# An attention block: the first two row blocks of wo are loaded through ScalarE's queue

## The chip, the cores and the metric

The kernel runs on the 8 cores of one Trainium2 chip. Each core works on one of the 8 images by itself; nothing is exchanged. The time is device microseconds of the slowest core. Before the change it is 273.74 us, the median of 3 runs (273.73 to 273.75).

## The reference

For one image, with x of shape (2048, 512), all in fp32:

```python
q = x @ wq + bq            # 2048 x 64
k = x @ wk + bk            # 2048 x 64
v = x @ wv + bv            # 2048 x 512
energy = einsum('nr,mr->nm', q, k)
attn = softmax(energy, axis=-1)
out = (attn @ v) @ wo + bo
return out + x
```

## The kernel before

The two projections wv and wo are multiplied with each other first, W = wv @ wo, so that each key row of x is multiplied by W once and the output projection vanishes. To keep fp32 precision every operand is split: a "high" part is the operand cast to fp32r, a "low" part is the operand minus its high part, and each product is three matmuls (high x high, high x low, low x high). ScalarE makes most of the high parts and VectorE the low ones.

The program is written engine by engine, and each engine runs its list in the order in which it stands; semaphores are the only ties. What the change touches lies in the first 18 us, the making of W:

- SyncE's queue (L359 on) issues all loads. wvT and wo have 512 rows each, loaded in four row blocks k of 128 rows. For k = 0 and 1 (SPLIT_ROWS = 2) the order is wo's block (L373, 256 KB), the head of wvT's block (its first 256 columns, L374, 128 KB), the tail of wvT's block (L375, 128 KB). For k = 2 and 3 it is wvT's block (L377) and wo's block (L378). Then come the weights of k and q (L379), the first chunk of the transposed x in two halves (L382), three small biases, the other chunks (L365) and x itself (L391). All weights land in parts of the buffer `ring`.
- ScalarE (L438 on) waits for each block in turn and casts it to fp32r in `v_hi`: wo's block 0 (L443), wvT's tail 0 (L445), wo's block 1, tail 1, then blocks 2 and 3 (L448, L450), the weights of k and q (L452) and the first x chunk (L463). One semaphore stands for each load.
- VectorE casts wvT's heads of blocks 0 and 1 (L619), and subtracts for all low parts (L621, L613), later for the first x chunk (L636).
- TensorE first runs 17 warm-up matmuls (L1105) on a constant tile. Then, for row blocks 0 and 1, it works in two halves: tiles 0 and 1 of W need the head of wvT's block (L1117, L1124, L1128, two matmuls each), tiles 2 and 3 its tail (the same lines again). Blocks 2 and 3 need all of their block (L942 to L944). That makes 4 x 12 = 48 matmuls into the four banks `o_ps`. After them comes the projection of the first half chunk to k and q (into `kq_ps`), which waits for the low part of the x chunk, and then the values of the first tiles (`o_ps` from `w_hi`).

After that the scores, the exponentials and the weighted sums of four groups of 512 queries run, with TensorE busy nearly all the time.

Of the kernel before, what the change touches and what calls it, by code (L numbers as in the profile page):

```python
# [28 lines left out]
def attention_block(nc, x, xT, wkq, bkq_dram, wvT, bv, wo, bo, out):  # L29
# [7 lines left out]
    P = 128  # L37
# [30 lines left out]
    SPLIT_ROWS = 2  # L68
# [15 lines left out]
             (10, 8), (9, 11), (12, 10), (11, 13), (14, 12), (13, 15), (15, 14)]  # L84
    PAIR_AFTER = {(2 * i + j, 3): 4 * i + 2 * j for i in range(4) for j in range(2)}
    PAIR_ENDS = {(i + 1, 0): t for (i, _), t in PAIR_AFTER.items()}
    BETWEEN = 12

# [9 lines left out]
    with ExitStack() as ctx:  # L98
# [6 lines left out]
        def sem(name):  # L105
            return ctx.enter_context(nc.semaphore(name))
# [58 lines left out]
        w_in = ring[:, 0:2 * KT, :]  # L165
# [25 lines left out]
        def xt_src(c):  # L191

            if c % SLOTS == 0:
                return xt_in[:, :, :]
            at = NT + (c - 1) * TPX if c < EARLY else 2 * KT + (c - EARLY) * TPX
            return ring[:, at:at + TPX, :].rearrange("p a (b n) -> p (a b) n", n=XC)
# [16 lines left out]
        s_wo_in = [sem(f"s_wo_in{k}") for k in range(KT)]  # L213
# [116 lines left out]
        def frees(u):  # L330
            return KT + TPU // 2 + min(u, LAST - 1) * FINISHED
# [4 lines left out]
        def joins(u):  # L336
            return rests(u) + (TPU if u == LAST else 0)
# [14 lines left out]
        def unit_tile(c, j):  # L352
            return xnat[:, c % 2 * TPU + j, :]
# [5 lines left out]
        @block.sync  # L359
        def _(sp):  # L360
            def load_xT(c):

                if c >= SLOTS:
                    sp.wait_ge(s_xt_lo, 2 * (c - SLOTS) + 2)
                sp.dma_start(xt_src(c), xT_v[c]).then_inc(s_xt_in[c % SLOTS], 16)  # L365

            def xnat_unit(c):
                return xnat[:, c % 2 * TPU:(c % 2 + 1) * TPU, :]


            for k in range(SPLIT_ROWS):
                rows = slice(k * P, (k + 1) * P)
                sp.dma_start(w_in[:, 2 * k + 1, :], wo[rows, :]).then_inc(s_wo_in[k], 16)  # L373
                sp.dma_start(w_in[:, 2 * k, 0:HEAD], wvT[rows, 0:HEAD]).then_inc(s_wv_head[k], 16)  # L374
                sp.dma_start(w_in[:, 2 * k, HEAD:D], wvT[rows, HEAD:D]).then_inc(s_wv_in[k], 16)  # L375
            for k in range(SPLIT_ROWS, KT):
                sp.dma_start(w_in[:, 2 * k, :], wvT[k * P:(k + 1) * P, :]).then_inc(s_wv_in[k], 16)  # L377
                sp.dma_start(w_in[:, 2 * k + 1, :], wo[k * P:(k + 1) * P, :]).then_inc(s_wo_in[k], 16)  # L378
            sp.dma_start(wkq_in, wkq.rearrange("(t p) r -> p t r", p=P)).then_inc(s_wkq_in, 16)  # L379
            for h in range(2):  # L380
                ks = slice(h * KH, (h + 1) * KH)
                sp.dma_start(xt_src(0)[:, ks, :], xT_v[0, :, ks, :]).then_inc(s_xt_head if h == 0 else s_xt_in[0], 16)  # L382
            load_xT(1)
            sp.dma_start(bkq[:, :], bkq_dram.rearrange("(r a) -> r a", a=1)).then_inc(s_bkq_in, 16)
            sp.dma_start(bv_col[:, :], bv).then_inc(s_b_in, 16)
            sp.dma_start(bo_row, bo.rearrange("(a n) -> a n", a=1)).then_inc(s_b_in, 16)
            for c in range(2, NX):
                load_xT(c)

            for c in range(2):  # L390
                sp.dma_start(xnat_unit(c), x_v[c]).then_inc(s_x_in[c], 16)  # L391


            for c in range(LAST):
                sp.wait_ge(s_o_free, frees(c + 1))
                sp.wait_ge(s_joined, joins(c + 1))
                sp.dma_start(out_v[c], xnat_unit(c)).then_inc(s_stored[c], 16)
                if c + 2 < NU:
                    sp.wait_ge(s_stored[c], 16)
                    sp.dma_start(xnat_unit(c + 2), x_v[c + 2]).then_inc(s_x_in[c + 2], 16)  # L400

            for j in range(TPU - 1):
                sp.wait_ge(s_o_free, frees(LAST) + j + 1)
                sp.dma_start(out_v[LAST, :, j, :], unit_tile(LAST, j)).then_inc(s_stored[LAST], 16)
            for h in range(2):
                sp.wait_ge(s_o_free, frees(LAST) + TPU + 2 * h)
                sp.dma_start(out_v[LAST, :, TPU - 1, halves[h]],
                             unit_tile(LAST, TPU - 1)[:, halves[h]]).then_inc(s_stored[LAST], 16)
            for c in range(NU):
                sp.wait_ge(s_stored[c], 16 if c < LAST else 16 * (TPU + 1))  # L410
# [27 lines left out]
        @block.scalar  # L438
        def _(act):

            for k in range(SPLIT_ROWS):
                act.wait_ge(s_wo_in[k], 16)
                nc.scalar.copy(wvwo_hi[:, 2 * k + 1, :], w_in[:, 2 * k + 1, :]).then_inc(s_wvwo_hi, 1)  # L443
                act.wait_ge(s_wv_in[k], 16)
                nc.scalar.copy(wvwo_hi[:, 2 * k, HEAD:D], w_in[:, 2 * k, HEAD:D]).then_inc(s_wvwo_hi, 1)  # L445
# [802 lines left out]
```

## Time and profile before

| | |
|---|---|
| median of 3 runs | 273.74 us |
| the profiled execution | 273.72 us |
| its span on the slowest core (7) | 271.9 us |
| spans of all cores | 271.0 to 271.9 us |
| busy TensorE, VectorE, ScalarE | 98%, 87%, 53% |
| granted TensorE clock | 0.998 to 1.000 |
| moved in all | 19.47 MB, of it 14.95 MB by SyncE's queue |
| the DMA engines' share in the first five fortieths (to 34 us) | 6, 9, 9, 9, 5 tenths |

Every core's time counts from its own first instruction. In a timeline the first number is the start and the second how long the group lasted, both in us; the bracket says how long the engine was idle ahead of it, and what ended the idling. SPq is SyncE's queue; its row is the issuing of a load, not the transfer.

### The profile page before, as it was taken

The page shows a single profiled execution, that of the slowest core. Times are in us where ns is not written, and L with a number is a line of the kernel's source. Part 1 is how long each engine was busy: PE and PEld are TensorE (multiplying, and loading weights), DVE is VectorE, ACT ScalarE, POOL GpSimd, SP SyncE. Part 2 cuts the span into 40 slices and gives each one's busy share as a digit, 9 for nine tenths or more (in the row PEclk, how much of TensorE's full clock was granted, in tenths as well). Part 3 has the DMA queues.
Part 4 walks back from the last instruction along what each step waited for, and adds up shares of the span by engine and source line. Part 5 has one row for each costly group of instructions (what it writes and reads, how often), then busy time and mean ns, then how long its engine had stood idle before and what let it go on. Part 6 is the DMA issues. An engine that isn't in the chain of part 4 may idle for free.

```text
span 271.9 us, 5246 instructions; the slowest of 8 cores (271.0 to 271.9 us)
## 1 busy us (share of the span) xinstructions
PE 266.8 (98%) x2030; PEld 227.7 (84%) x2030; DVE 235.9 (87%) x427; ACT 145.1 (53%) x260; POOL 16.5 (6%) x16
## 2 busy tenths in 40 slices
PE   7999999999999999999999999999999999999994
PEld 6778799999988888888888888888888888888884
DVE  2677999687989998998999989999998999999922
ACT  3577585773378655443855554395554344556100
POOL 0000690000000004000000100000010000000000
PEclk9999999999999999999999999999999999999999
DMA  6999500000000006900034800002572000030032
GB/s 143 292 297 345 199 0 5 0 2 0 2 0 2 0 4 109 192 10 2 1 157 155 143 13 0 2 2 112 198 121 36 4 0 4 0 154 0 2 77 77
DMA packets 7418, 19.47 MB, mean 72 GB/s; under 512 B 865, under 2 KB 2145, under 8 KB 6498
## 3 DMA queue, kind: packets, MB, share of 16 engines
q1 hardware_dynamic: 5282, 14.95, 17.0%
q0 software_dynamic: 2112, 4.19, 9.1%
q8 instruction: 16, 0.26, 0.4%
q14 instruction: 8, 0.07, 0.1%
HBM read 10.75 MB, written 4.19 MB: 55 GB/s over the span
## 4 chain that ended last, share of the span: by engine, by line
PE 92%; DMA 3%; SPq 2%; DVE 0%; issue 0%; ACT 0%; DVEq 0%
PE o_ps L983 47%; PE s_ps L983 12%; PE kq_ps L983 12%; DMA xt_in<-in_xT_dram 3%; PE s_ps L1085 3%; PE s_ps L1086 3%; PE s_ps L1090 3%; PE kq_ps L1085 3%; PE kq_ps L1086 3%; PE kq_ps L1090 3%; PE o_ps L943 1%; PE o_ps L942 1%; PE o_ps L944 1%; PE kq_ps L942 1%; PE kq_ps L944 1%; PE kq_ps L943 1%
## 5 line engine op out<-in xcount | busy, mean ns | idle before, releaser
L675 DVE TENSOR_TENSOR key_max<-ring,key_max 128x512 f32<-128x512 f32 x56 | 38.5, 687 | 5.8 <-ACT ring L503 4.9
L511 ACT ACTIVATE prob_hi<-prob 128x512 fp32r<-128x512 f32 x36 | 22.9, 636 | 37.6 <-DVE prob L729 20.4
L983 PE MATMUL o_ps<-v_lo,prob_hi 64*128 64x512 f32 x168 | 33.3, 386 | 0.0
L983 PE MATMUL o_ps<-v_hi,prob_hi 64*128 64x512 f32 x168 | 33.3, 386 | 0.0
L983 PE MATMUL o_ps<-v_hi,prob_lo 64*128 64x512 f32 x168 | 33.3, 386 | 0.0
L512 ACT ACTIVATE prob<-prob 128x512 f32<-128x512 f32 x43 | 26.7, 620 | 0.0
L750 DVE TENSOR_TENSOR key_sum<-key_sum,prob 128x512 f32<-128x512 f32 x37 | 25.3, 684 | 0.0
L736 DVE TENSOR_TENSOR prob_lo<-prob,prob_hi 128x512 fp32r<-128x512 f32 x36 | 24.6, 683 | 0.3 <-ACT prob L512 0.3
L511 ACT ACTIVATE xt_hi<-xt_in 128x512 fp32r<-128x512 f32 x18 | 11.5, 639 | 19.5 <-DVE xt_in L729 13.0
L503 ACT COPY ring<-s_ps 128x512 f32<-128x512 f32 x32 | 17.6, 590 | 5.1 <-PE s_ps L983 5.1
L983 PEld LDWEIGHTS o_ps<-v_hi,prob_hi 64*128 64x128 f32 x168 | 16.3, 184 | 2.8
L983 PEld LDWEIGHTS o_ps<-v_hi,prob_lo 64*128 64x128 f32 x168 | 16.3, 184 | 2.7
L983 PEld LDWEIGHTS o_ps<-v_lo,prob_hi 64*128 64x128 f32 x168 | 16.3, 184 | 2.7
L983 PE MATMUL o_ps<-v_hi,xt_hi 64*128 64x512 f32 x88 | 17.4, 386 | 0.0
L983 PE MATMUL o_ps<-v_lo,xt_hi 64*128 64x512 f32 x88 | 17.4, 386 | 0.0
L983 PE MATMUL o_ps<-v_hi,xt_lo 64*128 64x512 f32 x88 | 17.4, 386 | 0.0
L983 PE MATMUL kq_ps<-v_hi,prob_hi 64*128 64x512 f32 x44 | 17.0, 386 | 0.0
L983 PE MATMUL s_ps<-v_hi,prob_hi 64*128 64x512 f32 x44 | 17.0, 386 | 0.0
L983 PE MATMUL kq_ps<-v_lo,prob_hi 64*128 64x512 f32 x44 | 17.0, 386 | 0.0
L983 PE MATMUL s_ps<-v_lo,prob_hi 64*128 64x512 f32 x44 | 17.0, 386 | 0.0
L983 PE MATMUL kq_ps<-v_hi,prob_lo 64*128 64x512 f32 x44 | 17.0, 386 | 0.0
L983 PE MATMUL s_ps<-v_hi,prob_lo 64*128 64x512 f32 x44 | 17.0, 386 | 0.0
(282 smaller groups left out, 800.2 us busy)
## 6 DMA issues: line engine op xcount, KB each, us to landing
xnat<-in_x_dram SPq DMA_DIRECT2D x4, 1024.0 KB, 9.6
xnat<-bias_row POOLq DMA_DIRECT2D x4, 1024.0 KB, 8.4
ring<-in_xT_dram SPq DMA_DIRECT2D x6, 512.0 KB, 10.2
out_dram<-xnat SPq DMA_DIRECT2D x3, 1024.0 KB, 3.9
ring<-in_wo_dram SPq DMA_DIRECT2D x4, 256.0 KB, 5.4
out_dram<-xnat SPq DMA_DIRECT2D x3, 256.0 KB, 3.4
ring<-in_wvT_dram SPq DMA_DIRECT2D x4, 128.0 KB, 4.7
ring<-in_wvT_dram SPq DMA_DIRECT2D x2, 256.0 KB, 5.9
```

The lines of the kernel that those rows point to most:

```text
L503: nc.scalar.copy(place(u, t), score_bank(u, k)[:, :]).then_inc(s_kept, 1)
L511: nc.scalar.activation(hi_of(n)[:, :], prob[i][:, :], ACT.Exp).then_inc(s_prob_hi, 1)
L512: nc.scalar.activation(prob[i][:, :], prob[i][:, :], ACT.Exp).then_inc(s_prob, 1)
L675: nc.vector.tensor_tensor(key_max[:, :], place(u, t), before, ALU.max).then_inc(s_key_max, 1)
L736: nc.vector.tensor_tensor(lo_of(n)[:, :], prob[n % DEPTH][:, :], read(hi_of(n)[:, :]), ALU.subtract).then_inc(s_prob_lo, 1)
L750: nc.vector.tensor_tensor(key_sum[:, :], before[:, :], prob[n % DEPTH][:, :], ALU.add).then_inc(s_key_sum, 1)
L942: nc.tensor.matmul(ps, stat_hi, mov_hi, start=first, stop=False)
L943: nc.tensor.matmul(ps, stat_hi, mov_lo, start=False, stop=False)
L983: return nc.tensor.matmul(ps, stat[rows, :], mov[rows, :], start=first, stop=last)
L1085: nc.tensor.matmul(ps[:, cols], hi, v_hi[:, m, cols], start=first, stop=False)
L1086: nc.tensor.matmul(ps[:, cols], hi, v_lo[:, m, cols], start=False, stop=False)
L1090: return nc.tensor.matmul(ps[:, cols], lo, v_hi[:, m, cols], start=False, stop=m == NT - 1)
```

## The change

The two loads of wo's row blocks 0 and 1 are taken out of SyncE's list and put at the head of ScalarE's, ahead of its first wait. Semaphores, sizes, places and all other loads are unchanged.

```diff
             for k in range(SPLIT_ROWS):
                 rows = slice(k * P, (k + 1) * P)
-                sp.dma_start(w_in[:, 2 * k + 1, :], wo[rows, :]).then_inc(s_wo_in[k], 16)
                 sp.dma_start(w_in[:, 2 * k, 0:HEAD], wvT[rows, 0:HEAD]).then_inc(s_wv_head[k], 16)
                 sp.dma_start(w_in[:, 2 * k, HEAD:D], wvT[rows, HEAD:D]).then_inc(s_wv_in[k], 16)
...
         @block.scalar
         def _(act):
 
+            for k in range(SPLIT_ROWS):
+                act.dma_start(w_in[:, 2 * k + 1, :], wo[k * P:(k + 1) * P, :]).then_inc(s_wo_in[k], 16)
             for k in range(SPLIT_ROWS):
                 act.wait_ge(s_wo_in[k], 16)
```

SyncE's list from its start, before (128x256 is a head or a tail of wvT, 128x512 a whole row block):

```order
L373 DMA ring<-in_wo_dram 128x512
L374 DMA ring<-in_wvT_dram 128x256
L375 DMA ring<-in_wvT_dram 128x256
L373 DMA ring<-in_wo_dram 128x512
L374 DMA ring<-in_wvT_dram 128x256
L375 DMA ring<-in_wvT_dram 128x256
L377 DMA ring<-in_wvT_dram 128x512
L378 DMA ring<-in_wo_dram 128x512
```

SyncE's list from its start, in the changed kernel, where each line number is one or two lower:

```order
L373 DMA ring<-in_wvT_dram 128x256
L374 DMA ring<-in_wvT_dram 128x256
L373 DMA ring<-in_wvT_dram 128x256
L374 DMA ring<-in_wvT_dram 128x256
L376 DMA ring<-in_wvT_dram 128x512
L377 DMA ring<-in_wo_dram 128x512
```

The loads of wo's blocks 0 and 1 are gone from it, and all that followed the first stands one or two places further ahead.

ScalarE's list from its start, before (`v_hi` takes the high parts of wo and wvT):

```order
L443 ACT_TABLE_LOAD
L443 CAST v_hi<-ring 128x512 [waits s_wo_in0]
L445 CAST v_hi<-ring 128x256 [waits s_wv_in0]
L443 CAST v_hi<-ring 128x512 [waits s_wo_in1]
L445 CAST v_hi<-ring 128x256 [waits s_wv_in1]
```

ScalarE's list from its start, in the changed kernel:

```order
L441 DMA ring<-in_wo_dram 128x512 x2
L444 ACT_TABLE_LOAD
L444 CAST v_hi<-ring 128x512 [waits s_wo_in0]
L446 CAST v_hi<-ring 128x256 [waits s_wv_in0]
L444 CAST v_hi<-ring 128x512 [waits s_wo_in1]
```

Both loads stand ahead of the table load, and the order of the casts is the same.

## Rows read from the trace of the kernel before

**Rows 1.** Cores: span and mean granted clock of three cores.
```profile
core 1: 271.8 us, clock 1.000
core 5: 271.2 us, clock 0.999
core 7: 271.9 us, clock 0.998
```

**Rows 2.** Timeline of core 7, SyncE's queue: start, length, line, load.
```profile
0.75 0.38 SPq L373 DMA_DIRECT2D ring<-in_wo_dram  x1
1.18 0.42 SPq L374 DMA_DIRECT2D ring<-in_wvT_dram  x1
...
3.53 0.43 SPq L377 DMA_DIRECT2D ring<-in_wvT_dram  x1
...
6.20 1.43 SPq L382 DMA_DIRECT2D xt_in<-in_xT_dram  x2
```

**Rows 3.** Timeline of core 7, ScalarE.
```profile
0.74 1.28 ACT L443 ACT_TABLE_LOAD   x1 [0.74 <-PEq L1238]
3.75 0.62 ACT L443 CAST v_hi<-ring 128x512 fp32r<-128x512 f32 x1 [1.72 <-DMA ring<-in_wo_dram]
5.95 0.41 ACT L445 CAST v_hi<-ring 128x256 fp32r<-128x256 f32 x1 [1.58 <-DMA ring<-in_wvT_dram]
7.11 0.62 ACT L443 CAST v_hi<-ring 128x512 fp32r<-128x512 f32 x1 [0.75 <-DMA ring<-in_wo_dram]
...
15.65 1.22 ACT L463 CAST xt_hi<-xt_in 128x512 fp32r<-128x512 f32 x2 [0.28 <-DMA xt_in<-in_xT_dram]
```

**Rows 4.** Timeline of core 7, VectorE.
```profile
4.87 0.29 DVE L619 CAST v_hi<-ring 128x256 fp32r<-128x256 f32 x1 [3.73 <-DMA ring<-in_wvT_dram]
...
7.92 0.29 DVE L619 CAST v_hi<-ring 128x256 fp32r<-128x256 f32 x1 [1.10 <-DMA ring<-in_wvT_dram]
...
16.31 1.29 DVE L636 TENSOR_TENSOR xt_lo<-xt_in,xt_hi 128x512 fp32r<-128x512 f32 x2 [0.21 <-ACT xt_hi L463]
```

**Rows 5.** Timeline of core 7, TensorE; lengths include the pipeline's end.
```profile
1.20 3.78 PE L1105 MATMUL s_ps<-prob_hi 128*128 128x256 f32 x17 [1.20 <-DVE prob_hi L608]
...
5.22 0.73 PE L1117 MATMUL o_ps<-v_hi 128*128 128x512 f32 x2 [0.24 <-DVE v_hi L619]
...
6.85 0.62 PE L1117 MATMUL o_ps<-v_hi 128*128 128x512 f32 x2
...
8.26 0.74 PE L1117 MATMUL o_ps<-v_hi 128*128 128x512 f32 x2
...
16.57 0.39 PE L944 MATMUL o_ps<-v_hi,v_lo 128*128 128x512 f32 x1
...
17.14 0.36 PE L942 MATMUL kq_ps<-xt_hi,wkq_hi 128*128 128x256 f32 x1 [0.19 <-DVE xt_lo L636]
```

**Rows 6.** Windows, core 7: busy PE, PEld, DVE, ACT, POOL; clock, DMA share, GB/s.
```profile
0.00:4.00 4.00, 2.80 (x13) 2.80 (x14) 0.31 (x2) 1.54 (x2) 0.20 (x4) 1.00 0.48 128
3.00:4.00 1.00, 1.00 (x7) 1.00 (x6) 0.00 (x0) 0.25 (x1) 0.00 (x0) 1.00 0.89 279
4.00:5.00 1.00, 0.98 (x6) 0.78 (x5) 0.13 (x1) 0.36 (x1) 0.00 (x0) 1.00 0.91 75
5.00:6.00 1.00, 0.78 (x3) 0.60 (x4) 0.97 (x3) 0.05 (x1) 0.00 (x0) 1.00 1.00 201
6.00:7.00 1.00, 1.00 (x5) 0.63 (x4) 0.65 (x2) 0.36 (x1) 0.00 (x0) 1.00 1.04 249
```

**Rows 7.** Timeline of core 1, VectorE: the head of block 0.
```profile
5.18 0.29 DVE L619 CAST v_hi<-ring 128x256 fp32r<-128x256 f32 x1 [4.04 <-DMA ring<-in_wvT_dram]
```

**Rows 8.** Timeline of core 5, ScalarE and TensorE.
```profile
7.61 0.62 ACT L443 CAST v_hi<-ring 128x512 fp32r<-128x512 f32 x1 [1.20 <-DMA ring<-in_wo_dram]
...
6.46 0.73 PE L1117 MATMUL o_ps<-v_hi 128*128 128x512 f32 x2 [0.25 <-ACT v_hi L445]
...
8.55 0.73 PE L1117 MATMUL o_ps<-v_hi 128*128 128x512 f32 x2 [0.43 <-DVE v_hi L619]
```

## The prediction

> **What bounds the kernel now.** I read the cores first: core 7 is the slowest at 271.9 us, core 1 follows at 271.8, core 5 stands at 271.2 [rows 1]. The profiled execution took 273.72 us, 1.8 more than core 7's span; the median shown is 273.74, so I count from 273.72 and need no correction. What this kernel can tell from no change is 0.2%, or 0.55 us: below 273.19 is faster, above 274.29 slower.
>
> Then the timelines of core 7 before 18 us, as the change touches nothing later. TensorE multiplies wv by wo in four row blocks of 12 matmuls, in which block 0 and block 1 are split in a first half (columns of wvT's head) and a second half (its tail). It starts at 5.22, reaches the second half of block 0 at 6.85, block 1 at 8.26, and its last of the 48 starts at 16.57, so that it ends near 16.80 [rows 5]. The key and query projection starts at 17.14, and from there to the end are 271.9 - 17.14 = 254.8 us of nearly gapless TensorE. So the price of the edit is how far this start at 17.14 moves, on the core that ends last.
>
> Two things end just before it: the 48 matmuls (16.80), and the low part of the first x chunk. Its load is issued at 6.20 and its cast starts at 15.65 [rows 2, 3], its subtraction at 16.31, of two that take 1.29 [rows 4]: the first is ready near 16.96. On core 7 the load of xT is last by 0.16 us, the matmuls next. On core 1, where the head lands at 5.18 [rows 7], the matmuls start later and are last.
>
> Last, the loads. SyncE issues one in 0.43 us, and one each 0.47 us: five from 1.18 to 3.53 [rows 2]. They land in the order of issue: wo block 0 (cast at 3.75), head 0 (4.87), tail 0 (5.95), wo block 1 (7.11), head 1 (7.92) [rows 3, 4]. The DMA engines are not waiting for issues most of that time: their share is 0.89 to 1.04 in each microsecond from 3 to 7, yet the rate falls to 75 GB/s from 4 to 5 [rows 6]. Long packets, not missing work, make that hole.
>
> **The change part by part.** *Issues.* Two issues leave SyncE, and every issue behind them comes earlier: head 0 by 0.43 us (1.18 to 0.75), tail 0 too, and all from wvT's block 2 on by 2 x 0.47 = 0.93. ScalarE gets two issues of 0.43 us ahead of its table load. That load takes 1.28 us from 0.74 [rows 3]; it would run from 1.65 to 2.95, and the first cast waits for data until 3.75, so 0.8 us of cover remain. Cost 0. Even if each issue took twice as long, the load would end at 3.8. No instruction is queued behind the issues but this load and the casts.
>
> *How much earlier the data come.* Between 0 (the engines are the limit) and 0.93 us (issue is the limit). The shares of 0.89 to 1.04 speak for the lower end; the first stretch, where the first 4 us average 128 GB/s and later ones reach 279 [rows 6], for some gain. I take 0.3 us, nearer to the low end.
>
> *Which data come first.* In bytes: wo's block is 262 kB, a head or a tail 131. Core 7 has moved 4 x 128 = 512 kB at 4.0 and so 233 at 3.0, 587 at 5.0, 788 at 6.0, 1037 at 7.0 [rows 6]. So in the old order wo 0 (262) is through at 3.10 and cast 0.65 later; head 0 (393) at 3.57, 1.3 later; wo 1 (786) at 6.0, 1.1 later. With two queues by turns, wo 0 and head 0 share the first 393 kB, and wo 1 shares the next with tail 0, which is no longer ahead of it. This is the edit's real price: tail 0 moves from mark 524 to mark 786.
>
> *First half.* wo 0 at mark 393: 3.57 - 0.3 + 0.65 to 1.3 = 3.9 to 4.6, cast 0.62: 4.5 to 5.2. TensorE is not free before its warm-up matmuls end at 1.20 + 3.78 = 4.98 [rows 5]. Start 5.1, against 5.22. Its half takes 6.85 - 5.22 = 1.63: it ends at 6.75.
>
> *Second half.* tail 0 at mark 786: 6.0 + 1.1 - 0.3 = 6.8, the cast of 0.41 and some 0.05 to TensorE: 7.25. A wait of 0.5 us that is not there now. Its half takes 8.26 - 6.85 = 1.41: it ends at 8.65. Head 1, cast on VectorE (0.29), is there at 7.92 - 0.3 + 0.3 = 7.9 and no longer waited for. Block 1 starts at 8.65, 0.4 later than now. Behind the wait stand only TensorE's own matmuls; ScalarE's cast of wo 1 follows that of tail 0 and is not needed before 8.65.
>
> *Blocks 1 to 3.* They take 16.80 - 8.26 = 8.54 us. At the pace of the second half, 6 matmuls in 1.41 us or 0.235 each [rows 5], 36 need 8.46; the rest are short waits for casts, which shrink when TensorE starts later and data come no later. Between 8.46 and 8.54 I take 8.5: the end is near 17.15. The x chunk's low part is ready at 16.96 - 0.3 = 16.66 and is now hidden.
>
> *Sum.* The projection starts at 17.2 instead of 17.14: +0.05 us, 273.72 + 0.05 = 273.8. A gain of 0.3 in the loads and a loss of 0.4 in the order nearly cancel, since xT was last on this core and the matmuls take its place. Core 5 loses more: its wo 1 was cast at 7.61, its second half began at 6.46 and block 1 at 8.55 [rows 8]; tail 0 at 7.61 - 0.3 makes the second half start at 7.75, block 1 at 9.15: +0.6, 271.8, still no later than core 7. Core 1, which starts late anyway, reaches its second half about when tail 0 comes.
>
> Bounds of the two unknowns on core 7, all else equal: data 0.93 earlier and tail 0 not held up gives a start at 16.4 (below); data not earlier and tail 0 at the old wo 1 gives 17.5.
>
> On the gain of 0.3: the shares near 1.0 [rows 6] say that the engines, not the issues, are short. The Trainium skill (DMA: Bandwidth & Descriptors, Issuing engines are not separate DMA queues) speaks against the edit in the same way: loads of all issuers run on the same 16 engines and interleave, and a second issuer saves issue time alone. By that rule with no issue time to save, the sum would be 274.1 in place of 273.8; by that, the trace of the microseconds from 3 to 7 agrees.
>
> **Rivals.** *A: issue was the limit.* All loads land 0.93 earlier and tail 0 is there in time. xT's low part is ready at 16.03; TensorE starts at its floor 4.98 and needs 48 x 0.235 = 11.3 us: 16.3, projection at 16.4. -0.75: 273.0. For it: the 0.47 us spacing at 131 kB is 279 GB/s, no more than the engines moved from 3 to 4. Against it: the engines' shares, and that the hole from 4 to 5 is not for lack of issues. Every one of the late cores must gain, core 1 too.
>
> *B: the two queues issue by turns at SyncE's pace.* Nothing is earlier, and the order is wo 0, head 0, wo 1, tail 0. tail 0 lands where wo 1 did, 7.11, is cast by 7.5, its half ends at 8.95, the matmuls at 17.45, the projection starts at 17.5: +0.35, 274.1. For it: a spacing of 0.47 with 0.43 busy leaves open whether the sequencer or something shared behind it sets the pace; no row shows two issuers at once. The Trainium skill (Perfetto Trace Analysis, DMA Instruction — HWDGE) says that the descriptor generator is one block, shared by the two sequencers and locked by one at a time. What hangs on it is that ScalarE's and SyncE's issues would then be longer than 0.43 or stand one behind another.
>
> *C, the other side: tail 0 falls into the slow stretch.* Its packets, issued behind or among wo 1's, end when the whole 917 kB up to head 1 are in, or on a core whose wo 1 is as late as core 5's. For tail 0 at 7.92: cast by 8.35, half done at 9.8, matmuls at 18.0, projection 18.05: +0.9, 274.6. It counts as slower from tail 0 landing at 7.6 on (then block 1 at 9.45, projection at 17.7). For it: wo 1's landing is 7.11 here and 7.61 on core 5 [rows 3, 8], with nothing ahead of it changed. Against it: in bytes tail 0 is ahead of head 1 in its own queue, and the earlier issue works against it.
>
> *D: nothing moves,* as xT sets the end and lands when it did: 273.7. It lies within my own range.
>
> **How the numbers follow.** My case 0.42 at 273.8, its own range 273.4 to 274.1. D 0.15 at 273.7. A 0.11 at 273.0. B 0.17 at 274.1. C 0.15 at 274.6. Faster by over 0.2%: most of A, 0.10. Slower: C and a little of B, whose late cores can pass 274.29, 0.18. Same: the rest, 0.72. The range leaves out the outer half of A and of C: 273.1 to 274.4.
>
> **What would show it.** Right: two issues on ScalarE before the table load, that load over by 3.8; block 2's issue near 2.6 instead of 3.53; tail 0's cast 0.5 to 1.2 later than 5.95 and close to wo 1's; TensorE idle ahead of block 0's second half and not ahead of block 1; the projection between 16.9 and 17.5. Wrong: tail 0 landing as before or earlier (then by turns is not how they share), issues stretched beyond 0.43 (B), the x chunk's cast before 15.0 (A), a second half starting after 8.0 (C), or a start of the projection that moves without the end, which would mean that something behind it has slack.

## The result and the profile after

The changed kernel takes 275.44 us, the median of 5 runs (275.01 to 275.62), against 273.75 on the same chip: a ratio of 1.0058, 95% interval 1.0045 to 1.0071. It is 0.6% slower, and the forecast of 273.8 (273.1 to 274.4) was wrong. In a few executions one die shows a lower granted clock and a much longer time (single times above 295 us); they are left out of every ratio and count here, though not of the medians.

The cores of the profiled execution (275.62 us): span and mean granted clock.

```profile
core 0: 271.0 us, clock 1.000
core 1: 273.8 us, clock 1.000
core 2: 273.4 us, clock 0.999
core 3: 271.5 us, clock 1.000
core 4: 273.4 us, clock 0.999
core 5: 270.8 us, clock 1.000
core 6: 270.8 us, clock 1.000
core 7: 273.6 us, clock 1.000
```

There are two groups: four cores end as the eight did before (271.0 to 271.9) or a little earlier, and cores 1, 2, 4 and 7 need some 2.5 us more. The other four timed executions have one or two late cores each (273.2 to 273.6), not the same ones. Late cores are not new: of the 95 executions of the kernel before that ran beside the experiments below, 16 have a core at 272.9 to 274.3 and take 274.7 to 276.1 us. With the change all five have one. So the question is what differs between a late core and one on time, and why the change makes one in every execution.

The timeline of core 1, the slowest: start, length, line and operation; in the bracket the idle time ahead and what ended it.

```profile
0.74 0.89 ACTq L441 DMA_DIRECT2D ring<-in_wo_dram  x2
1.66 1.28 ACT L444 ACT_TABLE_LOAD   x1 [1.66 <-PEq L1239]
5.95 0.62 ACT L444 CAST v_hi<-ring 128x512 fp32r<-128x512 f32 x1 [3.01 <-DMA ring<-in_wo_dram]
7.27 0.41 ACT L446 CAST v_hi<-ring 128x256 fp32r<-128x256 f32 x1 [0.69 <-DMA ring<-in_wvT_dram]
...
16.20 1.25 ACT L464 CAST xt_hi<-xt_in 128x512 fp32r<-128x512 f32 x2 [1.42 <-DMA xt_in<-in_xT_dram]
...
0.75 0.38 SPq L373 DMA_DIRECT2D ring<-in_wvT_dram  x1
1.19 0.41 SPq L374 DMA_DIRECT2D ring<-in_wvT_dram  x1
...
2.59 0.43 SPq L376 DMA_DIRECT2D ring<-in_wvT_dram  x1
...
5.77 0.29 DVE L620 CAST v_hi<-ring 128x256 fp32r<-128x256 f32 x1 [4.62 <-DMA ring<-in_wvT_dram]
...
1.20 4.00 PE L1106 MATMUL s_ps<-prob_hi 128*128 128x256 f32 x17 [1.20 <-DVE prob_hi L609]
6.72 1.19 PE L1118 MATMUL o_ps<-v_hi 128*128 128x512 f32 x2 [1.52 <-ACT v_hi L444]
7.70 1.05 PE L1125 MATMUL o_ps<-v_hi,v_lo 128*128 128x512 f32 x2
...
9.41 1.05 PE L1118 MATMUL o_ps<-v_hi 128*128 128x512 f32 x2
...
10.97 0.63 PE L1129 MATMUL o_ps<-v_lo,v_hi 128*128 128x512 f32 x2
...
19.60 0.28 PE L943 MATMUL kq_ps<-xt_hi,wkq_hi 128*128 128x256 f32 x1
```

Two things went wrong at once. wo's block 0 is cast at 5.95, where core 7 before cast it at 3.75 [rows 3], and TensorE, done with its warm-up at 5.20, idles 1.52 us. Then its matmuls come every 0.43 us: a pair starts at 7.70, the second pair behind it at 9.41. Only from about 10.7 do they come every 0.23, the pace of before [rows 5]. 512 columns in 0.43 us is the 1.2 GHz level; 0.23 us is near 2.4 GHz. The "granted clock" column does not show this stretch (it reads 1.00, below); the spacing of the starts does.

The pace did not fall in the gap. The 17 warm-up matmuls ahead of it took 4.00 us with the pipeline's end, 0.235 each for 256 columns, and that is near the 1.2 GHz level too. Core 0, which works on without a gap, also starts its products at that level and leaves it at about 6.7:

```profile
5.00 1.05 PE L1118 MATMUL o_ps<-v_hi 128*128 128x512 f32 x2
...
6.70 0.66 PE L1129 MATMUL o_ps<-v_lo,v_hi 128*128 128x512 f32 x2
7.20 0.62 PE L1118 MATMUL o_ps<-v_hi 128*128 128x512 f32 x2
```

On the four cores on time the starts come every 0.23 us from 5.4 to 6.7 on, on the four late ones only from 9.8 to 10.7 on. The gap puts the faster clock off.

The price follows from two differences to core 7 before. The start is 6.72 - 5.22 = 1.50 later. The 48 matmuls, counted to the end of the last one's 0.23, take 12.88 instead of 11.58, 1.30 more. The old wait of 0.34 for xT (17.14 - 16.80) is gone: 1.50 + 1.30 - 0.34 = 2.46, the projection starts at 19.60 instead of 17.14. From there to the end are 254.2 us instead of 254.8, so later waits take back 0.6: 271.9 + 2.46 - 0.6 = 273.8, the span. The whole of the loss lies ahead of the projection.

How fast the loads ran: windows of core 1 and then of core 0, which is on time. Columns: window, its length, busy PE, PEld, DVE, ACT, POOL with counts, granted clock, DMA share, GB/s.

```profile
2.00:3.00 1.00, 1.00 (x6) 1.00 (x6) 0.00 (x0) 0.94 (x1) 0.00 (x0) 1.00 0.63 171
3.00:4.00 1.00, 1.00 (x7) 1.00 (x6) 0.00 (x0) 0.00 (x0) 0.00 (x0) 1.00 0.60 183
4.00:5.00 1.00, 1.00 (x6) 0.90 (x5) 0.00 (x0) 0.00 (x0) 0.00 (x0) 1.00 0.77 228
5.00:6.00 1.00, 0.20 (x1) 0.00 (x0) 0.23 (x1) 0.05 (x1) 0.00 (x0) 1.00 1.23 234
...
8.00:9.00 1.00, 1.00 (x4) 0.71 (x4) 0.97 (x4) 0.60 (x3) 0.00 (x0) 1.00 1.07 326
...
2.00:3.00 1.00, 1.00 (x6) 1.00 (x6) 0.00 (x0) 0.95 (x1) 0.00 (x0) 1.00 0.93 303
3.00:4.00 1.00, 1.00 (x7) 1.00 (x6) 0.40 (x2) 0.26 (x1) 0.00 (x0) 1.00 1.07 354
```

From 2 to 4 us core 0 gets 657 kB and core 1 354 kB. So it is on all eight: the late cores move 99 to 215 GB/s in these two microseconds, those on time 239 to 337. But the 354 kB of core 1 are still more than the 262 kB of wo 0, and wo 0 is cast only at 5.95. The packets of ScalarE's queue (q10), which holds nothing but wo 0 and wo 1, show more: their number, MB and share up to 4.0 and up to 5.0 us on core 1, then up to 3.0 and up to 4.0 on core 0.

```profile
q10 hardware_dynamic: 106, 0.21, 16.1%
q10 hardware_dynamic: 190, 0.37, 24.2%
...
q10 hardware_dynamic: 102, 0.21, 21.6%
q10 hardware_dynamic: 226, 0.43, 30.8%
```

Core 1 passes the 262 kB of wo 0 on this queue at about 4.3, but wo 0 is cast 1.6 us later, and by 5.0 packets worth at least 0.11 MB of wo 1 have been started. Core 0 passes them at about 3.2, and wo 0 is cast at 3.75, 0.5 later. So two things come together on core 1: it gets fewer bytes, and the last packets of wo 0 come in while those of wo 1 and of SyncE's loads are under way. Which packet belongs to which load the trace does not say. Tail 0 and wo 1 come in later still; they are cast at 7.27 and 7.58.

### The profile page after: what moved, and what is told of

It is laid out like the page before. It is cut to its first block, busy times and chain, and to the rows that moved or that the text cites. A ratio compares the mean times of both kernels' runs of the same rounds, so it can differ in the third digit from the quotient of the medians.

```text
span 273.8 us, 5246 instructions; the slowest of 8 cores (270.8 to 273.8 us)
## 1 busy us (share of the span) xinstructions
PE 268.2 (98%) x2030; PEld 226.0 (83%) x2030; DVE 236.2 (86%) x427; ACT 145.5 (53%) x260; POOL 16.5 (6%) x16
## 4 chain that ended last, share of the span: by engine, by line
PE 96%; DMA 2%; ACT 0%; DVE 0%; issue 0%; DVEq 0%
PE o_ps L984 46%; PE s_ps L984 12%; PE kq_ps L984 12%; PE s_ps L1086 3%; PE s_ps L1087 3%; PE s_ps L1091 3%; PE kq_ps L1087 3%; PE kq_ps L1091 3%; PE kq_ps L1086 3%; PE o_ps L944 2%; PE o_ps L943 2%; PE o_ps L945 2%; DMA ring<-in_wo_dram 2%; PE o_ps L1118 1%; PE o_ps L1125 1%; PE o_ps L1129 1%
## 5 line engine op out<-in xcount | busy, mean ns | idle before, releaser
L984 PE MATMUL o_ps<-v_hi,prob_lo 64*128 64x512 f32 x168 | 32.7, 386 | 0.0
L984 PE MATMUL o_ps<-v_hi,prob_hi 64*128 64x512 f32 x168 | 32.7, 386 | 0.0
L984 PE MATMUL o_ps<-v_lo,prob_hi 64*128 64x512 f32 x168 | 32.7, 386 | 0.0
L512 ACT ACTIVATE xt_hi<-xt_in 128x512 fp32r<-128x512 f32 x18 | 11.5, 638 | 19.5 <-DVE xt_in L730 13.0
L984 PEld LDWEIGHTS o_ps<-v_hi,prob_hi 64*128 64x128 f32 x168 | 15.7, 184 | 3.4
L984 PEld LDWEIGHTS o_ps<-v_hi,prob_lo 64*128 64x128 f32 x168 | 15.7, 184 | 3.3
```

The lines of the kernel that those rows point to most:

```text
L512: nc.scalar.activation(hi_of(n)[:, :], prob[i][:, :], ACT.Exp).then_inc(s_prob_hi, 1)
L984: return nc.tensor.matmul(ps, stat[rows, :], mov[rows, :], start=first, stop=last)
```

## The experiments

Two theories stood at first. *Sharing:* with wo 1 in flight beside wo 0, the first load is held up. *Pace:* what costs is the gap behind the warm-up, since TensorE works at half pace behind it. They are two links of one chain: first the loads are moved one by one, then the gap is made and filled with the loads left in place. Times are medians; the kernel before ran beside each, with medians of 273.74 to 274.23 us.

### Which load does it

One of the two loads alone (the other back in its old place).

```diff
+ act.dma_start(w_in[:, 1, :], wo[0:P, :]).then_inc(s_wo_in[0], 16)       # e1: wo 0 alone
+ act.dma_start(w_in[:, 3, :], wo[P:2 * P, :]).then_inc(s_wo_in[1], 16)   # e2: wo 1 alone
```

> The changed kernel with wo block 1 back in SyncE's list, between tail 0 and head 1; only wo block 0 is issued by ScalarE. Theory S (a load shares with everything issued beside it; wo 0 is late because head 0, tail 0 and wo 1 are in flight with it): with wo 1 out of the first 0.9 us, wo 0's cast starts between the kernel before (3.4 to 3.8) and the changed one (3.75 to 5.95), latest core about 5.0; TensorE starts by 5.7 everywhere, time 273.7 to 274.6. Theory Q (a load on ScalarE's queue lands late by itself): wo 0 as late as in the changed kernel on the late cores, 5.6 to 5.95, and 275.0 to 275.6. Theory H (SyncE's own loads, issued 0.43 earlier, are what takes wo 0's share): also near 275.

> The kernel before with only wo block 1 taken to ScalarE's queue; wo block 0 is first in SyncE's list as before. Theory S: wo 1 now shares the first stretch with wo 0 and head 0 and makes both late; wo 0's cast at 3.9 to 5.5 and time 274 to 275.3. Theory Q: wo 0 is on SyncE's queue and lands as before (3.4 to 3.8), TensorE starts as before, and only wo 1 may be late; time 273.7 to 274.1.

With wo 0 alone: 274.22 us, ratio 0.9999 (0.9979 to 1.0020), no change. With wo 1 alone: 276.97, 1.0083 (1.0054 to 1.0111), as bad as both or worse, though wo 0 is the first load of its own queue, and more than the 274 to 275.3 that theory S expected. ScalarE's cast of wo 0 on core 5, first with wo 0 moved, then with wo 1 moved, and there VectorE's cast of head 0:

```profile
4.68 0.62 ACT L445 CAST v_hi<-ring 128x512 fp32r<-128x512 f32 x1 [2.21 <-DMA ring<-in_wo_dram]
```

```profile
5.58 0.62 ACT L445 CAST v_hi<-ring 128x512 fp32r<-128x512 f32 x1 [3.11 <-DMA ring<-in_wo_dram]
...
7.03 0.29 DVE L621 CAST v_hi<-ring 128x256 fp32r<-128x256 f32 x1 [5.88 <-DMA ring<-in_wvT_dram]
```

Over the eight cores wo 0 is cast from 3.98 to 5.00 in the first, from 3.94 to 6.27 in the second, where head 0 is as late as 7.15. So the harm is done by wo 1, the load that nobody waits for yet.

Is it wo 1's own move, or any 256 KB more beside the first ones? The kernel before, with one more load of that size on ScalarE, into space that x fills later:

```diff
+ act.dma_start(xnat[:, 0, :], wo[P:2 * P, :]).then_inc(s_spare, 16)
```

> The kernel before, untouched, with one more load of 256 KB (wo's block 1 into a place that nobody reads until x is loaded over it) issued by ScalarE at its start. It takes no load out of SyncE's list and none is issued earlier. Theory S: wo 0 and head 0 share with it; head 0, the second of block 0's loads, is cast at 5 to 7 on the late cores, as with wo block 1 alone on ScalarE's queue, and the time is 275 to 277. Theory H or an effect of the moved order: as the kernel before, 273.7 to 274.3, plus at most 0.3 for the added bytes.

276.75 us, 1.0106 (1.0084 to 1.0127). Cores 1, 3, 4 and 7 are late (273.6 to 275.2), with wo 0 cast at 5.63 to 6.05 and head 0 at 6.28 to 6.80; on the other four wo 0 is there at 3.84 to 3.88. All old loads keep their queue and order, and the loss appears. (The extra bytes also bring wo 1 later on every core, cast at 7.86 to 8.56 instead of 6.35 to 7.61, which is part of this larger ratio.)

### The order, without a second queue

SyncE alone issues, in the order in which the changed kernel's two queues would alternate:

```diff
+ for k, part in [(0, 0), (0, 1), (1, 0), (0, 2), (1, 1), (1, 2)]:   # 0: wo, 1: head, 2: tail
+     load_row(k, part)
```

> All on SyncE's queue in the order in which the changed kernel's loads are issued: wo 0, head 0, wo 1, tail 0, head 1, tail 1, one each 0.47 us. Theory M (the order of the bytes alone): the time of the changed kernel, since the marks are the same; above 274.5. Theory C (being in flight together within the first 0.9 us is what makes wo 0 late, not its place): wo 0 lands first, by 3.9 as in the kernel before, TensorE starts by 5.5; tail 0 is late as forecast (cast at 6.5 to 7.8) and costs a gap in block 0; 273.8 to 274.6.

273.98 us, 0.9997 (0.9983 to 1.0012): no change. Core 4, ScalarE and TensorE:

```profile
3.80 0.62 ACT L450 CAST v_hi<-ring 128x512 fp32r<-128x512 f32 x1 [1.78 <-DMA ring<-in_wo_dram]
7.49 0.41 ACT L452 CAST v_hi<-ring 128x256 fp32r<-128x256 f32 x1 [3.07 <-DMA ring<-in_wvT_dram]
...
7.95 0.73 PE L1124 MATMUL o_ps<-v_hi 128*128 128x512 f32 x2 [1.42 <-ACT v_hi L452]
```

This is the forecast's own picture: wo 0 in time, tail 0 at 6.62 to 7.49 on the eight cores, a wait ahead of the second half (here 1.42 us), block 1 at 8.58 to 9.45, the projection at 16.88 to 17.63. It costs nothing that can be measured. The order alone is harmless: in one queue wo 0 is cast at 3.26 to 4.29 on all cores, though wo 1 is issued 0.9 us behind it.

Two other orders in one queue put wo 0 at mark 524 and at mark 393:

```diff
+ for k, part in [(0, 1), (0, 2), (0, 0), (1, 0), (1, 1), (1, 2)]:   # e6
+ for k, part in [(0, 1), (0, 0), (0, 2), (1, 0), (1, 1), (1, 2)]:   # e7
```

> All on SyncE's queue again, in the order head 0, tail 0, wo 0, wo 1, head 1, tail 1: wo 0 stands at the 524 kB mark, where sharing with its three companions puts it. Theory M (the order of the bytes is what counts, the queue is not): wo 0's cast at 4.7 to 6.0, the place of tail 0 before; TensorE starts at 5.4 to 6.7 and on its late cores runs at 0.43 us a matmul; 274.6 to 276. Theory Q (the second queue is the damage): one queue costs no more than the moved start, wo 0 by 5.0, 273.7 to 274.3.

> All on SyncE's queue in the order head 0, wo 0, tail 0, wo 1: only the first two change places, so that wo 0 stands at the 393 kB mark, as when one queue each issues them. Theory M and C agree that wo 0 is cast at 3.9 to 5.0, since wo 1 is far behind it, and TensorE starts by 5.8; 273.8 to 274.5. If wo 0 is cast at 5.6 or later on some cores, its place at 393 kB is enough to make it late, and wo 1 isn't needed.

wo 0 third: 275.62 us, 1.0082 (1.0063 to 1.0102), cast at 4.62 to 6.04. wo 0 second: 275.12, 1.0040 (1.0024 to 1.0056), cast at 3.96 to 5.49. wo 0 third comes out as theory M had it, which had missed with the order before this one (above 274.5 expected); wo 0 second misses its 273.8 to 274.5. So a lateness of wo 0 costs without any second queue, and sooner than I had thought. With wo 0 third, all cores but one have a gap of 0.49 to 1.65 us behind the warm-up, and cores 3 and 6 run at 0.43 us a matmul behind it (spans 273.6 and 273.3). For the second, the profiled execution itself (274.27) is only 0.4 us longer and shows no core at half pace; there xT is late (first chunk's cast at 16.65 on one core), so its 0.4% is not explained by what this profile shows. The other nine executions each have at least one core at 272.8 to 274.2, as late cores have elsewhere, but none of them was profiled.

Is a load on ScalarE's queue served worse? Head 0 alone there:

```diff
+ act.dma_start(w_in[:, 0, 0:HEAD], wvT[0:P, 0:HEAD]).then_inc(s_wv_head[0], 16)
```

> The mirror of wo 0 alone on ScalarE's queue: head 0 alone is issued there, wo 0 is first in SyncE's list, tail 0 and wo 1 follow it. Both loads of block 0 are in flight together as before, on exchanged queues. Theory C (what is in flight together shares, whichever queue): wo 0 cast at 3.7 to 5.0, head 0 at 3.7 to 5.0, 273.7 to 274.4, as with wo 0 alone. Theory Q (ScalarE's queue is served later): wo 0 by 3.8 everywhere, head 0 late, up to 5.9, 274.5 or more.

273.91 us, 1.0001 (0.9981 to 1.0020); wo 0 at 3.64 to 4.84, head 0 at 3.83 to 5.02. No. The two loads of block 0 on two queues do no harm while wo 1 stands behind them in SyncE's; another load of 256 KB early on ScalarE's does.

Last of this kind: both on ScalarE, but wo 1 issued only behind its cast of wo 0, so that wo 0 is alone.

```diff
  nc.scalar.copy(wvwo_hi[:, 1, :], w_in[:, 1, :])
+ act.dma_start(w_in[:, 3, :], wo[P:2 * P, :]).then_inc(s_wo_in[1], 16)
```

> The changed kernel, but ScalarE issues wo block 1 only behind its cast of wo block 0, so some 4.5 us into the kernel instead of 1.2. Theory S (wo 1 in flight beside block 0's loads is the damage): wo 0's cast at 3.9 to 5.0 and head 0 by 5.0 on every core, as with wo block 0 alone on ScalarE's queue; TensorE starts by 5.8. But wo 1 now lands near 7.0 to 8.0 behind block 2's loads, so the time is 273.9 to 274.6. Theory H (SyncE's loads, 0.43 to 0.93 earlier, do the damage): wo 0 up to 5.9 again, 275 or more.

281.46 us, 1.0276 (1.0247 to 1.0306), the worst miss of all. wo 0 is in time (3.86 to 5.00), but wo 1 is cast at 9.74 to 14.22. Core 5, ScalarE, and two windows of the same core:

```profile
5.01 0.35 ACTq L445 DMA_DIRECT2D ring<-in_wo_dram  x1
...
14.22 0.62 ACT L443 CAST v_hi<-ring 128x512 fp32r<-128x512 f32 x1 [8.29 <-DMA ring<-in_wo_dram]
...
8.00:12.00 4.00, 3.00 (x8) 2.00 (x6) 0.00 (x0) 0.00 (x0) 0.00 (x0) 1.00 0.98 263
...
16.00:20.00 4.00, 4.00 (x11) 3.12 (x10) 4.00 (x7) 2.79 (x6) 0.00 (x0) 0.50 0.98 335
```

The load is alone in its queue and takes 9.2 us, while 4 x 263 = 1052 kB pass from 8 to 12 us alone. SyncE's loads of the later blocks are in flight by then. From 5 to 8 us no packet of ScalarE's queue (q10) starts, and from 8 to 12 it gets about a fifth of the bytes:

```profile
q1 hardware_dynamic: 802, 0.82, 80.1%
q10 hardware_dynamic: 123, 0.23, 18.2%
```

I had expected it to be served at once, since its queue was empty. (TensorE then idles for about 4 us and works at a granted clock of 0.50 from 16 to 20, at 1.2 GHz, which adds to the loss.)

### What the gap costs by itself

First the gap without any load moved. In the kernel before, TensorE's first product also waits for tail 0's low part. And the same wait with a warm-up of 25 matmuls, so that TensorE works through most of the wait.

```diff
+ pe.wait_ge(s_wvwo_lo, 2)
- WARM = 17
+ WARM = 25      # in the second kernel only
```

> The kernel before with one added wait and no load touched: TensorE's first product also waits for the low part of tail 0, which leaves a gap from 5.0 to 5.9 or 6.9 behind the warm-up, as long as the late cores' of the changed kernel. Theory P (the gap itself costs pace): on some cores 8 to 12 matmuls take 0.43 us; a core so hit ends 1.5 to 2.0 later than its late start alone explains, 274.8 to 276.5. Rival (the pace comes from the loads that are still running): the 48 matmuls take 11.1 to 11.6 us from the start, 274.0 to 274.6.

> The same added wait with 25 warm-up matmuls, so that TensorE starts its products at the same time but without the gap. Theory P: pace 0.23 from the first product, 273.9 to 274.6, and faster than the one with the gap by 0.8 or more. Rival: no difference between the two.

The wait alone: 275.54 us, 1.0046 (1.0029 to 1.0063). With 25 warm-up matmuls: 274.3, 1.0000 (0.9982 to 1.0017). The kernel before took 273.74 beside them. Both hold TensorE's start back to about 6 or later (6.02 to 7.01, and 5.96 to 6.70). TensorE of core 7 in either:

```profile
1.20 3.99 PE L1106 MATMUL s_ps<-prob_hi 128*128 128x256 f32 x17 [1.20 <-DVE prob_hi L609]
6.67 1.22 PE L1119 MATMUL o_ps<-v_hi 128*128 128x512 f32 x2 [1.48 <-DVE v_lo L614]
7.69 1.05 PE L1126 MATMUL o_ps<-v_hi,v_lo 128*128 128x512 f32 x2
```

```profile
1.20 5.70 PE L1106 MATMUL s_ps<-prob_hi 128*128 128x256 f32 x25 [1.20 <-DVE prob_hi L609]
6.70 0.95 PE L1119 MATMUL o_ps<-v_hi 128*128 128x512 f32 x2
7.49 0.63 PE L1126 MATMUL o_ps<-v_hi,v_lo 128*128 128x512 f32 x2
```

Same start, 6.67 and 6.70; with the gap the 48 take 13.92 us, without it 11.27. In the first kernel cores 3 and 7 do this (13.13 and 13.92 us; spans 273.7 and 274.8) and the other six run at full pace behind gaps of 0.9 to 1.8 us (11.01 to 11.33). A start at 6.7 costs 0.2% at most, the end of the interval; the half pace behind a gap costs the rest. The 17 warm-up matmuls of cores 3 and 7 are slow to their end (4.00 and 3.99 us), while with 25 the faster one is reached before or in the first products on every core.

Then the changed kernel with its gap filled, and the kernel before with the same warm-up as a control:

```diff
- WARM = 17
+ WARM = 25      # 21 in the third kernel, 20 in the fourth
```

> The changed kernel with 25 warm-up matmuls on TensorE in place of 17, which at 0.222 us each end at 1.20 + 5.55 = 6.75 instead of 4.98. Theory P (the late start costs twice: 1.5 us of idle TensorE and then 9 to 12 matmuls at 0.43 instead of 0.23): the late cores start at about 6.75 as now, but run the 48 matmuls in 11.1 to 11.6 us instead of 12.5 to 13.0, projection near 18.2 on all cores, time 274.5 to 274.8, faster than the changed kernel by 0.6 to 1.1. Rival (the 0.43 pace comes from late data, the casts of wo's low parts): 48 matmuls take 12.5 us and more again and the time stays at 275.0 to 275.6.

> The kernel before with 25 warm-up matmuls instead of 17: the control of the last one. No data are late here, so the longer warm-up only holds the start back to about 6.7. Theory P: all cores then run the 48 matmuls at 0.23, in 11.0 to 11.3 us, projection at 17.8 to 18.0, time 273.74 + 0.8 = 274.4 to 274.8, like the changed kernel with the same warm-up, since the load order then no longer matters. Rival as above: the two differ by over 0.5 us.

> The changed kernel with 21 warm-up matmuls (end at 5.86). Theory P: on the late cores the gap ahead of the first product falls from 1.2 to 1.5 us to 0.5 to 0.8 and the pace of 0.43 mostly goes; 273.8 to 274.5. Rival: a start as late as 6.7 costs the same whatever stands before it; 275.

> The kernel before with 20 warm-up matmuls instead of 17, ending at 5.6 instead of 5.0. Theory P (TensorE at 0.43 us a matmul behind a gap or in the first matmuls): cores that start at 5.0 now and run their first 4 matmuls at 0.42 lose nothing, and the rare core whose head 0 lands late keeps its pace; 0 to 0.3 faster than the kernel before. Rival: the warm-up only holds back, as with 25: 0 to 0.3 slower.

The changed kernel with 25: 274.28 us, 0.9997 (0.9984 to 1.0010); the loss is gone. wo 0 is as late as ever on cores 0, 3, 5 and 7 (5.61 to 6.01), but their 48 matmuls take 10.99 to 11.18 us. The kernel before with 25 takes 274.44, 1.0008 (0.9997 to 1.0019), and with 20 274.03, 1.0001 (0.9985 to 1.0018): warm-up alone wins nothing measurable where there is no gap. What it may take away is the late core now and then: in these 19 executions no core passes 272.8. With 21 in the changed kernel the ratio is 1.0014 (0.9989 to 1.0040), and the times fall into two groups, six of 273.57 to 273.97 and four of 275.32 to 275.68, and in the slow ones one core stands at 273.5 to 273.9. 21 often suffices; 25 did in all eight executions here.

At last the two harmless pieces together, wo 0 alone on ScalarE and 19 warm-up matmuls, to see whether anything beats the kernel before:

> Only wo block 0 on ScalarE's queue, and 19 warm-up matmuls (end at 5.42). The candidate: the loads behind block 1 are issued 0.47 earlier, and the cores that start at 5.3 to 5.8 have no gap before it. 0 to 0.4 faster than the kernel before; if the issue time saved is worth nothing, as the shares of the DMA engines say, 0 to 0.2 slower.

274.04 us, 1.0006 (0.9990 to 1.0021). Nothing does: no version here is faster than the kernel before.

## Why the prediction was wrong, step by step

**Issues: right.** ScalarE's two issues take 0.89 us together, its table load runs from 1.66 to 2.94 (forecast 1.65 to 2.95), and block 2's issue starts at 2.59 (forecast 2.60). Rival B falls: SyncE's issues beside them last 0.38 and 0.41 us, as long as without company [rows 2]. By the rule cited for B (the Trainium skill, Perfetto Trace Analysis, DMA Instruction — HWDGE), one issuer would have stood behind the other; the trace of these two disagrees.

**Data 0.3 us earlier: not seen.** The first x chunk is cast at 14.61 to 16.20, median 15.2, before at 14.07 to 15.65, median 15.2. Rival A is out, and D by the result. Only the four cores on time gain a little: their projection starts at 16.52 to 16.84, before at 16.70 to 17.14. That the engines, not the issues, were short was rightly read. The rule on issuers (the Trainium skill, DMA: Bandwidth & Descriptors, Issuing engines are not separate DMA queues) says that a second issuer saves issue time alone; the trace agrees in that no data came earlier. The 274.1 that the forecast took from it is still 1.3 below the result, because the order was not the price.

**Order: missed, and no part of the loss.** The forecast put tail 0 behind wo 1, with its cast at 6.8, and named "tail 0 landing as before or earlier" as a sign that the two queues do not share by turns. On the four cores on time that sign stands: tail 0 is cast at 4.51 to 5.22 and wo 1 only at 5.90 to 6.72. On the late ones tail 0 is cast at 6.54 to 7.27, with wo 1 close behind. On no core does TensorE wait ahead of the second half. What the forecast's order would have cost, the kernel with this order in one queue shows: tail 0 is cast at 6.62 to 7.49 (forecast 6.8), block 1 starts at 8.58 to 9.45 (forecast 8.65), and the time does not change.

**First half: the step that failed.** "wo 0 at mark 393 ... 3.9 to 4.6 ... Start 5.1, against 5.22" took it that two queues by turns share pairwise: wo 0 with head 0, then wo 1 with tail 0. But wo 1's load is issued 0.44 us behind wo 0's, long before wo 0 is in. Four cores have wo 0 at 3.75 to 4.60 as forecast; the four others at 5.61 to 5.95, and start at 6.37 to 6.72. Core 1 passes 393 kB at about 4.2 instead of the forecast's 3.3; with the forecast's own 0.65 to 1.3 us to the cast (an estimate) that makes 4.8 to 5.5. The rest is that wo 0 is not in at that mark: counted back from 5.95 by the same 0.65 to 1.3, 500 to 650 kB had passed. The forecast had looked for the danger in tail 0, which has 1.4 to 1.6 us of slack behind the first half, and gave none to the load that stands first on the path.

**Pace: a missing term.** All sums ran at 0.235 us a matmul from any start. By that, a start at 6.72 would give an end of the matmuls at 6.72 + 11.3 = 18.0 and, with 254.2 behind it and 1.8 outside the span, 274.0 for the execution: within what can't be told from no change. The kernels with a filled gap show just this. What made it 0.6% is that 7 to 9 matmuls on each late core took 0.43 us or more instead of 0.23. A trace of it was to be had: on core 1 of the kernel before TensorE starts behind a small gap at half pace, and catches up within three matmuls.

```profile
5.53 1.22 PE L1117 MATMUL o_ps<-v_hi 128*128 128x512 f32 x2 [0.33 <-DVE v_hi L619]
6.55 0.77 PE L1124 MATMUL o_ps<-v_hi,v_lo 128*128 128x512 f32 x2
```

**Rival C** had the sign, but its place was wrong: tail 0's lateness, up to 7.49 in one queue, was free. Its sum is also short: 9.8 and the 8.5 us of blocks 1 to 3 make 18.3, not 18.0, and so 274.9 instead of 274.6. That this lies near the result is luck. The forecast also counted from the cores of one execution. The time is the slowest core's, so a delay that takes one or two cores of eight, other ones each time, decides every run.

**What stays open.** Which core is late differs from run to run. In six profiles with late loads (the changed kernel, the same with 21 and with 25 warm-up matmuls, the one with wo 1 alone, with wo 1 held back, and with the spare load) exactly one core of each pair (0,1), (2,3), (4,5), (6,7) is late. With one load of block 0 alone on ScalarE's queue it is the same with smaller differences (wo 0 alone: 4.50 to 5.00 against 3.98 to 4.01). Taking the two timelines as nearly simultaneous, core 0 and core 1 together moved 474 and 537 kB in the third and fourth microsecond, divided 303 to 171 and 354 to 183. The Trainium skill (HBM Reference, Specifications (TRN2)) says that the two NeuronCores of a domain share its bandwidth, which would fit a contest within a pair; that the pairs are these, and why one side loses, no run here tests. Open too is why wo 1 on the second queue holds wo 0 up and wo 1 in third place of the first does not, and why wo 0 in second place of one queue costs 0.4%.

## What to carry to other kernels

A load on which the whole start hangs wants to stand first, with no further large load early on another queue: such a load was paid for by the first one, even when the first one's own place and queue didn't change. And splitting small loads over two queues saved no time where the DMA engines were already full. When a load of the first product may come late, keep TensorE working until it is there; here 8 more warm-up matmuls cost 0.2% at most and removed a loss of 0.6%. And price a delay on the core that has the worst luck, with the pace that TensorE has at that point, not the pace of its steady rows.

## What the runs showed of the hardware

- A load of 256 KB on an empty queue, issued at 4 to 5 us while the other queue had around 1 MB or more issued and not yet moved, landed 5.8 us (core 2) to 9.2 us (core 5) later. An empty queue is no priority; by equal turns at the 263 GB/s of core 5 it would have taken 2 x 262 / 263 = 2.0 us (an estimate).
- 17 warm-up matmuls of 256 columns in 4.00 us are 0.235 each, near the 1.2 GHz level. On many cores the warm-up ends before the clock has risen. Of the cores with 17 warm-up matmuls and a gap of 0.5 to 1.7 us behind them (the changed kernel, wo 0 alone, the gap alone, wo 0 second and third), none of the 7 whose warm-up took under 3.96 us, so that at least its last matmul was faster, started at half pace; of the 16 with 3.98 to 4.00 us 8 did. That fits a clock that had not risen when the gap came, but doesn't say why the other 8 came out of the gap at full pace. The profile's granted clock reads 1.00 in all of these stretches, in the slow warm-up too.
- Behind gaps of 1.8 us and more ahead of the first product something else happens on five of nine cores (two with wo 1 alone, three with the spare load): TensorE starts at full pace, and then the clock falls. Core 2 of the kernel with wo 1 alone, TensorE:

```profile
6.99 0.73 PE L1119 MATMUL o_ps<-v_hi 128*128 128x512 f32 x2 [1.93 <-DVE v_hi L621]
...
8.05 1.13 PE L1130 MATMUL o_ps<-v_lo,v_hi 128*128 128x512 f32 x2
8.98 1.05 PE L1119 MATMUL o_ps<-v_hi 128*128 128x512 f32 x2
```

It starts at full pace behind 1.93 us of idling, drops to half at about 8.2 while it is busy, and is back at 11.5. Here the granted clock does show it: 0.59 from 8 to 9 us, 0.50 from 9 to 11, 0.71 from 11 to 12.
